# Edge keys and row offsets stored by chunk instead of by partition in a two-layer graph kernel

## What was changed

Setup no longer stores the offsets as they lie (eight values in a row for each partition of a group). It puts offsets and keys in bfloat16-sized tiles, transposes them on TensorE in 13 blocks each, copies the result with ScalarE, and stores it so that a group in DRAM is 8 rows of 128 values, one row per chunk. The group loads stay one contiguous 2048-byte broadcast each, and the comparisons read a chunk's 128 values side by side. Two small tiles of setup move into spare room of another.

```diff
 # setup
+        edge_bank = tuple(d.bank[b][:].bitcast(BF16) for b in (4, 7))
+        fills = [(m, b, min(b + FILL, BLOCKS)) for m in range(2) for b in range(0, BLOCKS, FILL)]
 # SyncE
-            sp.wait_ge(rec_ready, 2)
+            sp.wait_ge(rec_ready, 1)
             sp.dma_start(d.rec..., rec...).then_inc(rec_stored, 16)
-            sp.dma_start(groups(d.dst_offset), rel16[:]).then_inc(stored, 16)
+            for m, (table, t) in enumerate(((d.offset_rows, rows_t[:, 0, :, :]), (d.key_rows, rows_t[:, 1, :, :].bitcast(I16)))):
+                rows = table.rearrange("(r q) -> r q", q=P)
+                sp.wait_ge(edges_copied, (m + 1) * len(fills) // 2)
+                sp.dma_start(rows[0:whole * P, :].rearrange("(b p) q -> p b q", p=P), t[:, 0:whole, :]).then_inc(stored, 16)
+                sp.dma_start(rows[whole * P:NG * J, :], t[0:rows_in(whole), whole, :]).then_inc(stored, 16)
 # ScalarE, between the square root and the normalisation of x
+            for n, (m, b0, b1) in enumerate(fills):
+                act.wait_ge(edges_turned, n + 1)
+                ...
+                        last = nc.scalar.copy(rows_t[...], edge_bank[n % 2][...])
+                last.then_inc(edges_copied, 1)
 # VectorE, offsets()
-                nc.vector.tensor_copy(rel16[:], rel_f).then_inc(rec_ready, 1)
+                nc.vector.tensor_copy(flipped[:, 0, :].rearrange("p (g j) -> p g j", j=J), rel_f)
+                nc.vector.tensor_copy(ident_b[:], d.ident[:])
+                nc.vector.tensor_scalar(key16[:, 1, :].rearrange("p (g j) -> p g j", j=J), src_f, PAT, None, ALU.add).then_inc(rec_ready, 1)
 # TensorE, after the section "deviations"
+            def turn_edges():
+                pe.wait_ge(rec_ready, 2)
+                for n, (m, b0, b1) in enumerate(fills):
+                    if n >= 2:
+                        pe.wait_ge(edges_copied, n - 1)
+                    for b in range(b0, b1):
+                        k = rows_in(b)
+                        last = nc.tensor.transpose(edge_bank[n % 2][0:k, (b - b0) * P:(b - b0 + 1) * P],
+                                                   flipped[:, m, b * P:b * P + k], ident_b[:])
+                    last.then_inc(edges_turned, 1)
 # first layer
-        key_b = sb("key_b", [P, 2, P, J], I16)
-        rel_b = sb("rel_b", [P, 2, P, J], BF16)
+        key_b = sb("key_b", [P, 2, J, P], I16)
+        rel_b = sb("rel_b", [P, 2, J, P], BF16)
-                    sp.dma_start(flat(rel_b[:, h, :, :]), everywhere(d.dst_offset, g)).then_inc(rel_in[h], 16)
-                    sp.dma_start(flat(key_b[:, h, :, :]), everywhere(d.src_key, g)).then_inc(key_in[h], 16)
+                    sp.dma_start(flat(rel_b[:, h, :, :]), everywhere(d.offset_rows, g)).then_inc(rel_in[h], 16)
+                    sp.dma_start(flat(key_b[:, h, :, :]), everywhere(d.key_rows, g)).then_inc(key_in[h], 16)
-                nc.vector.scalar_tensor_tensor(same[:, j, :], key_p[:, h, :, j], pat_f[:, j:j + 1], from_me_c,
+                nc.vector.scalar_tensor_tensor(same[:, j, :], key_p[:, h, j, :], pat_f[:, j:j + 1], from_me_c,
-                    nc.vector.tensor_scalar(spread_hot[:], rel_b[:, h, :, :].rearrange("p q j -> p j q"), d.part[:, 0:1], None,
+                    nc.vector.tensor_scalar(spread_hot[:], rel_b[:, h, :, :], d.part[:, 0:1], None,
 # second layer
-                             d.src_key[group_at(g)]...
+                             d.key_rows[group_at(g)]...
-                nc.vector.scalar_tensor_tensor(same[:, j, :], key_p[:, p, :, j], pat_f[:, j:j + 1], d.from_me[:],
+                nc.vector.scalar_tensor_tensor(same[:, j, :], key_p[:, p, j, :], pat_f[:, j:j + 1], d.from_me[:],
```

More of the change, by code:

```diff
@@ L128, in setup_and_degrees @@
         LAST = EC // HJ
+        GB = P // J
+        BLOCKS = -(-NG // GB)
+        FILL = 7
         T0 = 2 * S0
@@ L135, in setup_and_degrees @@
         key16 = sb("key16", [P, 2, EC], I16)
-        rel16 = sb("rel16", [P, NG, J], BF16)
+        rows_t = sb("rows_t", [P, 2, BLOCKS, P], BF16)
+        ident_b = sb("ident_b", [P, P], BF16)
+        flipped = key16[:].bitcast(BF16)
         rec = sb("rec", [P, NG, REC, J])
@@ L174, in setup_and_degrees @@
         flag = sb("flag", [1, 2])
-        rows3 = sb("rows3", [P, TILES, FINE], I16)
-        less3 = sb("less3", [P, TILES, FINE], BF16)
+        spare_words = d.places[:].rearrange("p m t q -> p (m t q)").bitcast(F32)[:, EC:EC + TILES * FINE]
+        rows3_words, less3_words = spare_words[:, 0:TILES * FINE // 2], spare_words[:, TILES * FINE // 2:]
+        by_tile = lambda a: a.rearrange("p (t k) -> p t k", k=FINE)
+        rows3, rows3_p, less3 = by_tile(rows3_words.bitcast(I16)), by_tile(rows3_words.bitcast(BF16)), by_tile(less3_words.bitcast(BF16))
         room = d.attr_sums
@@ L195, in setup_and_degrees @@
         place_bank, w_bank = d.bank[0:4], d.bank[4:6]
+        edge_bank = tuple(d.bank[b][:].bitcast(BF16) for b in (4, 7))
+        fills = [(m, b, min(b + FILL, BLOCKS)) for m in range(2) for b in range(0, BLOCKS, FILL)]
+        rows_in = lambda b: J * (min((b + 1) * GB, NG) - b * GB)
         batches = [(t, min(t + 4, SUPER)) for t in range(0, SUPER, 4)]
@@ L212, in setup_and_degrees @@
         rec_ready, rec_stored = sem("rec_ready"), sem("rec_stored")
+        edges_turned, edges_copied = sem("edges_turned"), sem("edges_copied")
         var_ready = sem("var_ready")
@@ L267, in _ @@
                     sp.dma_start(view[:, q, :], zeros[:]).then_inc(cleared, 16)
-            sp.wait_ge(rec_ready, 2)
+            sp.wait_ge(rec_ready, 1)
             sp.dma_start(d.rec.rearrange("g p r -> p g r"), rec[:].rearrange("p g r j -> p g (r j)")).then_inc(rec_stored, 16)
-            sp.dma_start(groups(d.dst_offset), rel16[:]).then_inc(stored, 16)
+            whole = BLOCKS - 1
+            for m, (table, t) in enumerate(((d.offset_rows, rows_t[:, 0, :, :]), (d.key_rows, rows_t[:, 1, :, :].bitcast(I16)))):
[3 more added lines that the diff above has]
+                sp.dma_start(rows[whole * P:NG * J, :], t[0:rows_in(whole), whole, :]).then_inc(stored, 16)
             piece = lambda t, r: t[:, r * GT:(r + 1) * GT, :]
@@ L275, in _ @@
                 sp.dma_start(piece(nodes(d.g), r), piece(x, r)).then_inc(stored, 16)
-            sp.wait_ge(stored, 16 * (1 + NT // GT))
+            sp.wait_ge(stored, 16 * (4 + NT // GT))
             sp.wait_ge(rec_stored, 16)
@@ L333, in _ @@
             nc.scalar.activation(stat[:, 2, :], stat[:, 1, :], ACT.Sqrt).then_inc(std_ready, 1)
+            for n, (m, b0, b1) in enumerate(fills):
+                act.wait_ge(edges_turned, n + 1)
+                k = rows_in(b1 - 1)
+                for rows, c0, c1 in ((P, b0, b1 if k == P else b1 - 1), (k, b1 - 1, b1 if k < P else b1 - 1)):
+                    if c0 < c1:
+                        last = nc.scalar.copy(rows_t[0:rows, m, c0:c1, :].rearrange("p b q -> p (b q)"), edge_bank[n % 2][0:rows, (c0 - b0) * P:(c1 - b0) * P])
+                last.then_inc(edges_copied, 1)
             act.wait_ge(scale_ready, 1)
@@ L443, in search_edges @@
                 dve.wait_ge(rows3_in, 16 * TILES)
-                link(nc.vector.tensor_tensor(in_twos(less3[:]), in_twos(rows3[:].bitcast(BF16)), node_keys(FINE), ALU.is_lt))
-                link(nc.vector.tensor_reduce(found[:], less3[:], AX_X, ALU.add))
+                link(nc.vector.tensor_tensor(in_twos(less3), in_twos(rows3_p), node_keys(FINE), ALU.is_lt))
+                link(nc.vector.tensor_reduce(found[:], less3, AX_X, ALU.add))
                 nc.vector.scalar_tensor_tensor(start[:], row3[:], float(FINE), found[:], ALU.mult, ALU.add).then_inc(start_ready, 1)
@@ L462, in offsets @@
             def offsets():
+                dve.wait_ge(runs_stored, 16 * 7)
                 dve.wait_ge(base_ready, 1)
@@ L500, in places @@
                 dve.wait_ge(rec_stored, 16)
+                dve.wait_ge(edges_turned, len(fills))
                 nc.vector.tensor_tensor(outside, place, per_node(first_at, SLOTS), ALU.is_lt)
@@ L616, in _ @@
             chunks(0, 1, False, False)
-            hooks = {"offsets": offsets, "search_edges": search_edges, "places": places}
+            hooks = {"offsets": offsets, "search_edges": search_edges, "deviations": turn_edges, "places": places}
             for begin, end, then in SECTIONS:
@@ L802, in _ @@
             everywhere = lambda a, g: a[group_at(g)].rearrange("(o e) -> o e", o=1).to_broadcast([P, GE])
-            flat = lambda t: t.rearrange("p q j -> p (q j)")
+            flat = lambda t: t.rearrange("p j q -> p (j q)")
             def slot(i, kk, last):
@@ L1563, in dense_sums @@
         key_words = shared(J * P)
-        key_b = key_words.bitcast(I16).rearrange("p (h q j) -> p h q j", h=2, j=J)
-        key_p = key_words.bitcast(BF16).rearrange("p (h q j) -> p h q j", h=2, j=J)
+        key_b = key_words.bitcast(I16).rearrange("p (h j q) -> p h j q", h=2, j=J)
```

(8 more changed lines are left out.)

## The program it belongs to

```python
h = relu(layernorm(x))
# layer 0: weighted, normalised neighbour sums
deg    = segment_sum(w, src);  dinv = rsqrt(deg)
x      = x + relu(segment_sum((dinv[src] * w * dinv[dst])[:, None] * (h @ K)[dst], src) + bias)
h = relu(layernorm(x))
# layer 1: messages both ways along every edge, with the edge attributes E
msg_fwd  = concat([h[src], E]) @ W_fwd + b_fwd      # summed at dst
msg_back = concat([h[dst], E]) @ W_back + b_back    # summed at src
agg = segment_sum(messages) / (count + eps)
x   = x + layernorm(leaky_relu(agg) + h) * gamma + beta
```

## Where the time went without the edit

| | |
|---|---|
| time, median of 3 runs | 4078.63 us (4073.11 to 4079.51) |
| profiled execution: time, span | 4065.94 us, 4064.0 us |
| TensorE busy | 3246.7 us (80%) |
| VectorE busy | 3039.9 us (75%) |
| ScalarE busy | 1575.4 us (39%) |
| GpSimd busy | 3064.5 us (75%) |
| DMA packets, of these under 512 B | 1055178, 630229 |

### Profiler output for the unedited kernel

How to read it: one execution, slowest core, us unless ns; L and a number is a source line. 1 busy time by engine, 2 the same in 40 slices (tenths; PEclk the granted TensorE clock), 3 DMA queues, 4 the chain that set the end, 5 groups by cost and what they waited for, 6 DMA issues and landing times. The chain is left out here.

```text
span 4064.0 us, 95147 instructions
## 1 busy us (share of the span) xinstructions
PE 3246.7 (80%) x28052; PEld 2699.3 (66%) x28052; DVE 3039.9 (75%) x7840; ACT 1575.4 (39%) x4146; POOL 3064.5 (75%) x1814
## 2 busy tenths in 40 slices
PE   3455699888988889888864699898988889899836
PEld 2444587777777777777744577676766767677626
DVE  9899898888888888888856777676767667667415
ACT  1030455555555555555535233232333323233204
POOL 5778688888888888888860788888888888888610
PEclk9787899999999999999986599999999999999968
DMA  9994687777777788777879588898888888888992
GB/s 167 269 272 19 147 146 141 140 135 135 146 136 136 140 143 138 145 136 136 147 121 252 91 138 142 136 141 133 137 139 129 137 135 140 130 134 142 140 160 73
DMA packets 1055178, 581.54 MB, mean 143 GB/s; under 512 B 630229, under 2 KB 966650, under 8 KB 1054660
## 3 DMA queue, kind: packets, MB, share of 16 engines
q0 software_dynamic: 257584, 174.71, 37.8%
q1 hardware_dynamic: 472952, 320.01, 31.1%
q10 hardware_dynamic: 324124, 80.38, 13.5%
HBM read 282.86 MB, written 238.07 MB: 128 GB/s over the span
## 5 line engine op out<-in xcount | busy, mean ns | idle before, releaser
L1704 POOL DMA_INDIRECT gcn_sums<-shared x784 | 1347.5, 1719 | 375.4 <-issue 205.1
L841 POOL DMA_INDIRECT gcn_sums<-fl_sums,fl_to_i x832 | 1385.6, 1665 | 281.9 <-DMA gcn_sums<-fl_sums,fl_to_i 141.3
L1896 PE MATMUL bank<-ds_counts,ds_parts 128*128 128x256 bf16 x3675 | 613.9, 280 | 73.3 <-ACT ds_row_stage L1995 71.4
L1931 ACT CAST ds_counts<-bank 128x392 bf16<-128x392 f32 x800 | 386.0, 487 | 673.7 <-PE bank L1855 541.5
L1069 ACT COPY fl_sums<-bank 128x256 f32<-128x256 f32 x832 | 313.0, 376 | 518.8 <-PE bank L996 347.2
L1896 PEld LDWEIGHTS bank<-ds_counts,ds_parts 128*128 128x128 bf16 x3675 | 359.9, 101 | 181.3 <-issue 84.7
L1918 PE MATMUL bank<-ds_turned,ds_now 128*128 128x512 bf16 (+1 forms) x1950 | 473.4, 381 | 7.5 <-DMA ds_turned<-ds_counts 6.9
L879 DVE SCALAR_TENSOR_TENSOR fl_same<-fl_key_b,fl_pat,bank 128x128 f32<-128x128 bf16 x832 | 357.8, 442 | 97.3 <-PE bank L996 70.0
L1875 PE MATMUL bank<-shared 128*128 128x128 f32 x1568 | 371.6, 321 | 21.9 <-DVE shared L1771 21.1
L991 PEld LDWEIGHTS bank<-fl_sum_hot,fl_attrs 128*128 128x128 f32 x1664 | 254.1, 192 | 176.7 <-issue 119.1
L1873 PE MATMUL bank<-shared 128*128 128x64 f32 x1568 | 287.1, 288 | 98.2 <-DVE attr_sums L1758 84.7
(11 more groups left out here) (266 smaller groups left out, 6352.5 us busy)
## 6 DMA issues: line engine op xcount, KB each, us to landing
fl_attrs<-in_edge_attr SPq DMA_DIRECT2D x104, 512.0 KB
shared<-in_edge_attr SPq DMA_DIRECT2D x194, 256.0 KB
fl_rel_b<-dst_offset SPq DMA_DIRECT2D x104, 256.0 KB
fl_key_b<-src_key SPq DMA_DIRECT2D x104, 256.0 KB
gcn_sums<-zeros SPq DMA_DIRECT2D x40, 640.0 KB
shared<-src_key SPq DMA_DIRECT2D x98, 256.0 KB
gcn_sums<-fl_sums,fl_to_i POOLq DMA_INDIRECT x832
near<-src_float SPq DMA_DIRECT2D x1, 12892.0 KB
```

The source lines that it names most:

```text
L841: nc.gpsimd.indirect_dma_start(out=d.tab_gcn[j % K], out_offset=bass.IndirectOffsetOnAxis(ap=to_i[:, (GPI * kk + gi) % 4, j:j + 1], axis=0 ...
L1704: nc.gpsimd.indirect_dma_start(out=d.tab_gcn[j % K].rearrange("n (two f) -> (n two) f", two=2), out_offset=bass.IndirectOffsetOnAxis(ap=to ...
L1896: ins = nc.tensor.matmul(row_bank[:, 0:2 * P], parts[:, tile, s, :], counts[:, h, tile, :, :].rearrange("p b q -> p (b q)"), start=(tile = ...
L1931: nc.scalar.copy(to, pair_bank[batch % B][:, 0:PB * HH].rearrange("p (c k) -> p k c", c=PB)).then_inc(pair_copied, 1)
```

## Measured

Run time stayed within half a per cent, down by 0.43%.

| | before | after |
|---|---|---|
| median of 7 runs | 4075.53 us (4070.01 to 4079.51) | 4059.95 us (4053.49 to 4068.72) |
| profiled execution: time, span | 4065.94 us, 4064.0 us | 4063.57 us, 4061.8 us |
| VectorE busy | 3039.9 us | 2860.3 us |
| GpSimd busy | 3064.5 us | 3035.7 us |
| DMA packets under 512 B | 630229 | 607653 |

The ratio is 0.9957, 95% interval 0.9946 to 0.9969: 0.43% faster, some 16 to 18 us, for 180 us less work of VectorE. The two profiled executions show little of it, 4065.94 against 4063.57 us: the profiled execution of before was quicker than all seven timed runs. A difference of 0.4% has to come from the timed runs; the profiles say what the instructions did.

What follows compares the result with a forecast made beforehand. GpSimd's scatter-adds were taken to pace both graph layers; 8 us of longer scatters, minus 6 us of waits, plus 3 us of setup gave +5 us on 4079 us: 4084 us, 8 in 10 between 4062 and 4102 us.

Steps and rivals of the forecast that it cites:

- What bounds the layers: Both graph layers: GpSimd's scatter-adds set the pace, 1385.6 and 1347.5 us; VectorE, where the layout acts, is behind in work.
- The key comparison: VectorE, first layer, 832 times 442 ns: reading keys side by side was expected to gain almost nothing.
- one float operation of 128 elements: Profiled scalar_tensor_tensor over unstrided float operands, 436 ns, taken as guide for the comparison with keys side by side.
- The one-hot: VectorE's one-hot of row offsets: from 1172 ns to about 0.64 us, saving 55 us off the pacing engine.
- a long float operation at two elements per cycle: Profiled tensor_scalar over 3200 unstrided elements, 1.83 us, used to forecast the one-hot's new length.
- The step that failed: First layer: the fast one-hot could hold up GpSimd and lengthen scatters by 5 to 15 us; 8 us counted.
- the whole stretch of 94 us: First layer: total scatter length above the shortest, from shortest 1552 ns and mean 1665 ns.
- case for the other side: Scatter stretch comes from VectorE's busy time; 55 us less takes 20 us out, 4061 us; faster by over 0.2% given 0.27.
- Waits and setup: Shorter VectorE work takes back 6 of 32 us of first-layer scatter waits; setup's added conversions, transposes and copies cost 3 us.
- the store in runs of 16 bytes: Setup: the new store of 256-byte rows replaces one of 16-byte runs, whose transfer nothing waits for; no time counted.

## Review

### Why the prediction was wrong

The cause first: the change is 0.43% faster because the one-hot of the row offsets in the first layer became a shorter instruction (1172 to 777 ns). GpSimd's scatter-adds, which pace that layer, wait beside it until it ends, and now wait less: those that overlap it took 1.96 us before and 1.62 us after. With the strided read of the offsets put back alone the ratio to the kernel before was 0.9994. With that strided read cut into two instructions of 0.70 us it was 0.9922. (Both kernels fetch other node rows, with the same work.) So neither the strided form nor VectorE's total time matters, but the length of one uninterrupted instruction of this kind.

- **What bounds the layers: right for the keys, and not for the one-hot.** The prediction said that GpSimd's scatters set the pace and that VectorE's savings lie off it. Putting back the strided keys of the first layer returned 81 us of VectorE work and gave a ratio of 0.9965 (0.9951 to 0.9978), against 0.9957 (0.9946 to 0.9969) for the change. The 41 us saved at the one-hot did act, through the scatters beside it.
- **The key comparison: wrong, without an effect that can be measured.** It was said to gain almost nothing, from one float operation of 128 elements that took 436 ns. It fell from 442 to 343 ns. That row was no guide: it reads one and the same tile through both operands and has another pair of operations. Two other operations of that shape took 282 and 284 ns in the same profile.
- **The one-hot: right in direction, mis-sized.** 0.64 us was forecast from a long float operation at two elements per cycle; 0.75 us at the median and 0.78 us on average was measured.
- **The step that failed.** The prediction added 8 us for scatters that the fast one-hot would hold up, and counted nothing for what the slow one had held up already; it gave no reason for that zero. The runs show the missing term. In the trace of before 55 scatters start inside the slow one-hot and 17 more meet it near their end, and they are 48 us longer for it in all. In the changed kernel the same waits come to 7 us, close to the 8 us forecast. Waits for the layer's bfloat16 tensor_tensor instructions rose meanwhile from 25 to 34 us, and the scatters lost 25 us of length net where 8 us more had been forecast. The trace of before had the answer: of the 48 first-layer scatters of over 2.2 us 40 overlap the slow one-hot, such as the one of 2.39 us that starts 0.21 us into it. The prediction worked out the whole stretch of 94 us from the mean of 1665 ns, and named VectorE's busy time as its source only in its case for the other side.
- **Waits and setup.** It took 6 us off for shorter waits; in the one pair of profiles the idle time ahead of the scatters grew by 21 us instead, as shorter scatters reach sooner the results and earlier scatters that they wait for. Setup was given 3 us; with setup alone changed the ratio was 1.0000 (0.9990 to 1.0010), so those 3 us neither show nor can be excluded. That ratio also fits the claim that nothing waits for the store in runs of 16 bytes.
- **The case for the other side** that it named, 4061 us, met the time with half of the mechanism, and so in part by luck: shorter VectorE work does shorten the scatters, but not in proportion to busy time. With the fast one-hot made twice, 1.53 us of VectorE work in a row, the kernel took 4059.69 us and kept the gain (ratio 0.9950).

Why an instruction's length should matter: a scatter's length can be worked out from the one-hot beside it. Of 361 scatters in eight kernels that start over 0.1 us into a one-hot and at least 0.11 us before its end, 357 take 1.55 us plus the time from 0.11 us after their start to the end of that instruction, within 0.03 us. Cut in two halves, the strided one-hot held 31 such scatters to the end of the first half (1.70 us on average) and none to the end of the second, though no gap lies between the halves. The Trainium skill's page "SBUF — State Buffer", section "SBUF: two separate sides", says that VectorE, in its two-port modes, and GpSimd share a pair of ports under an exclusive lock, held for a whole instruction, and that GpSimd cannot write the descriptors of its own DMAs meanwhile. The traces agree with a lock per instruction by the lengths just given. The page "Vector Engine (DVE) Microarchitecture Reference", section "Performance modes — why throughput varies by op and dtype", lists for the two-port mode of two results per cycle that the one source and the output lie in SBUF and that the outermost dimension is even (here it is 8), or odd and equal in both. By that rule the strided one-hot takes the pair too, and its 1172 ns are two ports slowed by the stride rather than one port at full rate. That it holds GpSimd up is shown (55 scatters before, mean 2.24 us); that it does so with both ports is not shown directly by any row.

Length alone isn't enough. Another long VectorE instruction of the layer reads one operand from PSUM, the matmul results; it takes 1218 ns, and 36 scatters that start over 0.1 us into it before the change take 1.56 us on average and 1.57 us at most:

```profile
470.56 1.22 DVE L855 TENSOR_TENSOR fl_sum_hot<-bank,fl_rec 128x1024 f32<-128x1024 f32 x1
...
470.75 1.57 POOL L841 DMA_INDIRECT gcn_sums<-fl_sums,fl_to_i  x1 [0.30 <-DMA gcn_sums<-fl_sums,fl_to_i]
```

And the one-hot of the offsets isn't the only one that holds scatters up. In the second layer two one-hots with both operands in SBUF do the same, here before the change:

```profile
2334.19 1.23 DVE L1805 TENSOR_TENSOR ds_lo_hot<-ds_numbers,ds_twos 128x2048 bf16<-128x2048 bf16 x1 [0.84 <-PE bank L1855]
2334.36 2.49 POOL L1704 DMA_INDIRECT gcn_sums<-shared  x1 [0.30 <-issue]
```

There 154 scatters start over 0.1 us into such an instruction of 1.22 or 0.98 us, and take 2.08 us on average. They account for 82 of the 131 us by which the second layer's scatters exceed their shortest time. The change leaves them as they are (92 of 128 us after), which fits with a second layer whose scatters stayed at 1.72 us. They are tensor_tensor operations with two tensor inputs, not the one-source kind of the rule above; why they hold scatters up too is open. No kernel had these cut or shortened.

What stays open: why the strided halves (0.9922) beat the contiguous one-hot (0.9957), though both leave the scatters beside them at 1.62 to 1.63 us. The first layer's scatters average 1617 ns in the one and 1635 ns in the other, so in these two profiles the difference lies in waits for other VectorE instructions. They differ in form and in number of instructions, and no kernel had the contiguous one in halves. Open too is how 25 us less of scatter length became 16 to 18 us of time, as the profiles taken differ by only 2 us.

### What to carry to other kernels

Where indirect DMAs from GpSimd set the pace, compare the mean of their lengths with the median, find the tail, and see which VectorE instruction lies under the long ones. Shorten or split that instruction before saving VectorE time in general. Here a split that added 0.23 us of work per group gave 0.78%, and 180 us less VectorE work, 41 us of it at this instruction, gave 0.43%. A mean well above the median (1665 against 1566 ns) is the sign, and in this kernel the second layer still has it (1715 ns). When a new form of an instruction is charged for holding up another engine, work out from the trace what the old form costs in the same way.

### What the runs showed of the hardware

- A stride of 16 bytes on 2-byte keys costs VectorE's comparison of 128 elements 99 ns (442 against 343 ns), or 0.77 ns for each element. The strided one-hot of 1024 elements took 1172 ns, the contiguous one 751 ns at the median; each half of the strided one about 0.70 us.
- A scatter that starts over 0.1 us into a VectorE one-hot from SBUF to SBUF waits until that one instruction ends (357 of 361 agree within 0.03 us). It gets through between two such instructions that follow each other without a gap (31 of 31 in the halved kernel).
- A VectorE instruction of 1218 ns with one operand in PSUM holds no scatter up at its start (36 scatters before the change, 1.57 us at most).
- The DMA engines went from 92% to 7% busy over 50 us of setup, with 22,600 fewer small packets in the whole kernel, and the kernel's time didn't move (ratio 1.0000 with setup alone changed).
